# A Mamba and mixture-of-experts block on eight cores: products over 64 or 16 partitions padded to 128, and TensorE's order at four waits

## The chip, the cores and the metric
The kernel runs on all 8 cores of one Trainium2 chip. Each core computes one of the 8 sequences on its own; there is no exchange between them. The metric is the device time of the slowest core in microseconds (us), the median of several runs.

## What is computed
For each sequence, x of 512 tokens x 256:

```
x = x + layernorm(mamba(layernorm(x)))
x = x + layernorm(ffn(layernorm(x)))
mamba: z, xBC, dt = split(u @ W_in)        W_in 256 x 1156, z 512, xBC 640, dt 4 heads
    xBC = silu(causal_conv4(xBC) + b);  x 4 heads x 128, B and C 64 wide, shared by the heads
    h_t = exp(A dt_t) h_(t-1) + dt_t B_t x_t ;  y_t = C_t h_t + D x_t   (done in chunks)
    y = rmsnorm(y * silu(z)) * norm_w ; return y @ W_out
ffn: probs = softmax(h @ router_w.T) of 16 experts, top 4, renormalised -> comb
    routed = sum_e comb_e * ((silu(h @ w_gate_e) * (h @ w_up_e)) @ w_down_e)     176 wide each
    shared = (silu(h @ sh_gate) * (h @ sh_up)) @ sh_down                         704 wide
    return routed + sigmoid(h @ sh_gate_w) * shared
```

All is float32. Most large products are done with each operand split into a high and a low part of the fp32r type and three products (high x high, high x low, low x high; `three`, L1082).

## The kernel before
Tokens are cut into 4 chunks of 128 (q = 0 to 3). Each engine has its list of work written out by hand; semaphores connect the lists, and each engine takes its instructions strictly in that order.

**Input.** TensorE projects BC (channels of B and C, on partitions 0 to 63 and 64 to 127), dt, the four heads of x, then the four heads of z (`project`, loop at about L1194). ScalarE starts each convolution (`conv_start`), VectorE adds the three older taps, ScalarE applies SiLU: `silu_b` to bc_act (64 partitions), `silu_c` twice, to the lower and the upper half of c_act, `silu_x(h)`, `silu_z(h)`. After z of head 0, TensorE turns B into token order (L1201, 64 rows), which ScalarE copies to b_tok. After z of head 1 it forms the scores C.B (L1208, 64 rows) and `log_decay(0)`.

**Scan.** For each chunk: `turn_x` transposes x, `scan_inside` multiplies with the decayed scores `mix`, `next_state` forms the chunk's state (output of 64 columns), and for q of 1 and more `scan_carried` adds the part that comes from the state: for each of the four heads one product `carried(q, h)` of 64 rows (L1224), heads 0 and 1 on partitions 0 to 63, heads 2 and 3 on 64 to 127. In between stands another piece of work (`meanwhile`) and a wait for `lower_rows_done`. VectorE makes its operand `ce` (`decay_c`, L794) from the started decay in PSUM and c_act, 128 x 256. Then VectorE adds the skip (`skip_path`), gates with z (`gate`, to yg), TensorE projects out (`project_out`, L1284) and sums squares; the norms follow on VectorE and GpSimd (`out_stats`, `residual`, `norm_stats`, `normalise`). VectorE's list (from `scale_x(0)` on) interleaves all of this. `turn_x2` transposes the normed tokens, ScalarE makes the high part of xt (`high_x2`), VectorE the low part (`low_x2`, L882).

**Feed-forward steps.** 34 steps s: the 6 shared chunks for the first half of the tokens, the same for the second half, then 22 routed chunks c = 6 to 27 for all tokens. `up(s)` forms gate (6 products) and up (6 products), `down(s - 2)` follows. The sixth shared chunk is only half filled (`is_half`, s = 5 and 11): its gate and up share one product, and its down step uses one product over 128 rows with the high and low part of the hidden values stacked (L1374), and one over 64 rows with the low weights (L1375). `up(0)` waits for the low part of xt, forms gate, waits for `mix_done` and `bw_done`, forms up; `rest_of_scan` (scan_carried(3), the last output projections and sums) follows it. The weights of a chunk are loaded by the sync queue (`load_raw`), split by ScalarE (`high_weights`, L558) and GpSimd (`low_weights`, L401), some steps ahead of use.

**Router.** `route` forms the logits, `turn_logits` turns them between gate and up of s = 6, VectorE does the softmax and top 4 between the hidden steps, TensorE turns `comb` in s = 10, ScalarE copies it to comb_hi and comb_t (`turn_comb`), VectorE makes comb_lo (L973), and TensorE spreads the first expert's row over all partitions by two products over 16 rows (`spread_first`, L1406 and L1407, after s = 11). The sync queue waits for comb_t, stores it, and loads `spread` for the later chunks (`load_spread`), then goes on with the weights from chunk 9.

GpSimd sets constants at the start (L353 to L362) before its first work, the power for the input norm (L374). TensorE keeps itself busy meanwhile with products on constants (L1098), which wait for `constants_set`.

## Time and profile before

| | us |
|---|---|
| median of 3 runs (lowest to highest) | 182.59 (182.45 to 182.88) |
| the profiled execution, its own time | 182.94 |
| its span, slowest core (all cores) | 181.2 (180.1 to 181.2) |
| TensorE busy | 170.5 |
| VectorE, ScalarE, GpSimd busy | 109.0, 90.8, 83.3 |

The span runs from a core's first to its last instruction; times in the rows are counted from its start. PE is TensorE, DVE VectorE, ACT ScalarE, POOL GpSimd, SPq the sync engine's queue. A product's operand form, as 64x128, gives partitions and columns. A busy time of a product includes its way through the array, in which the next has already begun: the distance of the starts tells what it costs. The TensorE clock was granted at 0.997 on average on this core. A product of two float32 operands is two instructions (passes) in the trace, a product of fp32r or a transpose is one.

### The profile page before, as it was taken

How to read it: one execution, taken by the hardware profiler on the slowest of the kernel's cores; microseconds unless marked ns; L12 is line 12 of the kernel's file. 1: busy time of each engine (PE TensorE's matmuls, PEld its weight loads, DVE VectorE, ACT ScalarE, POOL GpSimd, SP SyncE). 2: the span in 40 equal slices, each digit the busy share in tenths (PEclk: the TensorE clock that was granted, in tenths of full speed). 3: DMA queues.
4: the chain of work that ended last, by engine and by line, in shares of the span. 5: the costliest groups of instructions: out<-in, count | busy, mean ns of one | idle time of the engine just before them, and what ended most of it. 6: DMA issues, size and time to landing. Idle time of an engine off the chain costs nothing.

```text
span 181.2 us, 2886 instructions; the slowest of 8 cores (180.1 to 181.2 us)
## 1 busy us (share of the span) xinstructions
PE 170.5 (94%) x1021; PEld 145.8 (80%) x1021; DVE 109.0 (60%) x247; ACT 90.8 (50%) x161; POOL 83.3 (46%) x77
## 2 busy tenths in 40 slices
PE   5899998998999999999999999999999999999970
PEld 4577677896789988988788888888888888888860
DVE  0569997678758469656357754554444554554473
ACT  3375999663733644583256454444444444443321
POOL 3295599746668400174255644444444444440011
PEclk9999999999999999999999999999999999999998
DMA  5880800002333310014758699677676797430003
GB/s 137 176 233 19 220 25 0 2 0 87 101 51 87 113 64 0 5 40 118 260 142 183 187 162 173 166 197 211 148 159 161 157 127 107 131 66 0 0 0 116
DMA packets 11215, 19.61 MB, mean 108 GB/s; under 512 B 1840, under 2 KB 4784, under 8 KB 11200
## 3 DMA queue, kind: packets, MB, share of 16 engines
q1 hardware_dynamic: 10768, 19.27, 44.9%
q10 hardware_dynamic: 432, 0.15, 0.4%
q8 instruction: 8, 0.13, 0.3%
q14 instruction: 7, 0.06, 0.1%
HBM read 18.86 MB, written 0.56 MB: 107 GB/s over the span
## 4 chain that ended last, share of the span: by engine, by line
PE 79%; DVE 6%; DMA 5%; ACT 3%; issue 2%; SPq 1%; POOLq 1%; DVEq 0%; POOL 0%
PE bank L1084 16%; PE bank L1086 15%; PE bank L1085 15%; PE bank L1377 6%; PE bank L1379 6%; PE bank L1378 6%; DMA win_raw<-in_W_in 5%; PE bank L1284 4%; PE bank L1224 2%; DVE conv L726 1%; PE bank L1239 1%; DVE win_hi L706 1%; PE bank L1267 1%; PE bank L1166 1%; PE bank L1219 1%
## 5 line engine op out<-in xcount | busy, mean ns | idle before, releaser
L401 POOL TENSOR_TENSOR w_lo<-win_raw,w_hi 128x768 fp32r<-128x768 f32 x15 | 27.7, 1848 | 35.6 <-ACT w_hi L558 35.0
L619 ACT ACTIVATE seg_hi<-bank 128x512 fp32r<-128x512 f32 (+2 forms) x34 | 17.8, 523 | 43.0 <-DVE bank L998 43.0
L401 POOL TENSOR_TENSOR win_lo<-win_raw,win_hi 128x768 fp32r<-128x768 f32 (+1 forms) x13 | 23.4, 1804 | 25.3 <-ACT win_hi L558 24.7
L1011 DVE TENSOR_TENSOR seg_lo<-bank,seg_hi 128x512 fp32r<-128x512 f32 (+1 forms) x32 | 19.4, 607 | 16.8 <-ACT seg_hi L619 16.5
L995 DVE TENSOR_TENSOR weighted<-bank,spread 128x512 f32<-128x512 f32 x22 | 15.2, 692 | 23.1 <-ACT bank L609 23.0
L1084 PE MATMUL bank<-xt_hi,win_hi 128*128 128x512 f32 (+1 forms) x76 | 28.1, 370 | 0.0
L1086 PE MATMUL bank<-xt_hi,win_lo 128*128 128x512 f32 (+1 forms) x76 | 27.8, 366 | 0.0
L1085 PE MATMUL bank<-xt_lo,win_hi 128*128 128x512 f32 (+1 forms) x76 | 27.6, 363 | 0.0
L1084 PE MATMUL bank<-xt_hi,w_hi 128*128 128x512 f32 (+1 forms) x72 | 26.2, 365 | 0.4 <-DVE xt_lo L882 0.4
L1085 PE MATMUL bank<-xt_lo,w_hi 128*128 128x512 f32 (+1 forms) x72 | 25.7, 357 | 0.0
L1086 PE MATMUL bank<-xt_hi,w_lo 128*128 128x512 f32 (+1 forms) x72 | 25.7, 357 | 0.0
L998 DVE TENSOR_TENSOR bank<-weighted,bank 128x512 f32<-128x512 f32 (+2 forms) x34 | 20.4, 601 | 6.1 <-ACT weighted L607 3.0
L609 ACT ACTIVATE bank<-bank 128x512 f32<-128x512 f32 x22 | 12.8, 584 | 12.1 <-PE bank L1086 12.1
L1377 PE MATMUL bank<-w_hi,seg_hi 128*128 128x256 f32 x60 | 17.0, 284 | 0.0
L1379 PE MATMUL bank<-w_hi,seg_lo 128*128 128x256 f32 x60 | 16.9, 281 | 0.0
L1378 PE MATMUL bank<-w_lo,seg_hi 128*128 128x256 f32 x60 | 16.8, 280 | 0.0
L1086 PEld LDWEIGHTS bank<-xt_hi,win_lo 128*128 128x128 f32 x76 | 14.3, 188 | 2.6
L1085 PEld LDWEIGHTS bank<-xt_lo,win_hi 128*128 128x128 f32 x76 | 14.3, 188 | 2.0
L1084 PEld LDWEIGHTS bank<-xt_hi,win_hi 128*128 128x128 f32 x76 | 14.3, 188 | 2.0
L1084 PEld LDWEIGHTS bank<-xt_hi,w_hi 128*128 128x128 f32 x72 | 13.6, 188 | 2.8 <-issue 0.9
L1086 PEld LDWEIGHTS bank<-xt_hi,w_lo 128*128 128x128 f32 x72 | 13.6, 188 | 2.1
L1085 PEld LDWEIGHTS bank<-xt_lo,w_hi 128*128 128x128 f32 x72 | 13.5, 188 | 1.6
(198 smaller groups left out, 345.9 us busy)
## 6 DMA issues: line engine op xcount, KB each, us to landing
win_raw<-in_moe SPq DMA_DIRECT2D x27, 384.0 KB, 4.4
spread<-comb_scratch SPq DMA_DIRECT2D x7, 256.0 KB, 7.7
spread<-comb_scratch SPq DMA_DIRECT2D x4, 224.0 KB, 4.4
spread<-comb_scratch SPq DMA_DIRECT2D x4, 192.0 KB, 6.3
spread<-comb_scratch SPq DMA_DIRECT2D x4, 160.0 KB, 5.1
x_in<-in_x SPq DMA_DIRECT2D x2, 256.0 KB, 4.3
win_raw<-in_W_in SPq DMA_DIRECT2D x2, 256.0 KB, 7.6
win_raw<-in_W_in SPq DMA_DIRECT2D x1, 512.0 KB, 8.9
```

Source lines behind the costliest of these rows:

```text
L401: nc.gpsimd.tensor_tensor(w_lo[slot_of(c)][:, w_cols(c)], raw[c % RAW_SLOTS][:, w_cols(c)], f32(w_hi[slot_of(c)][:, w_cols(c)]), ALU.subtr ...
L609: nc.scalar.activation(p_g[b][:], p_g[b][:], ACT.Silu).then_inc(sem("silu_g_done"), 1)
L619: nc.scalar.activation(h_hi[s % H_SLOTS][rows, cols], hidden_bank(s)[rows, cols], ACT.Copy).then_inc(sem("h_hi_done"), 1)
L995: nc.vector.tensor_tensor(weighted[b][:], p_g[b][:], spread[r % SPREAD_SLOTS][:], ALU.mult).then_inc(sem("weighted_done"), 1)
L998: nc.vector.tensor_tensor(hidden_bank(s)[rows, cols], weighted[b][rows, cols], hidden_bank(s)[rows, cols], ALU.mult).then_inc(sem("hidden_ ...
L1011: nc.vector.tensor_tensor(dst, hidden_bank(s)[rows, cols], f32(h_hi[s % H_SLOTS][rows, cols]), ALU.subtract).then_inc(sem("h_lo_done"), 1)
L1084: nc.tensor.matmul(dst, lh, rh, start=start, stop=False)
L1085: nc.tensor.matmul(dst, lh, rl, start=False, stop=False)
L1086: return nc.tensor.matmul(dst, ll, rh, start=False, stop=stop)
L1377: nc.tensor.matmul(dst, hh[:, tokens(q)], hi, start=(s == (0, EARLY)[q // PAIR] and q % PAIR == 0), stop=False, skip_group_check=True)
L1378: nc.tensor.matmul(dst, hh[:, tokens(q)], lo, start=False, stop=False, skip_group_check=True)
L1379: last = nc.tensor.matmul(dst, hl[:, tokens(q)], hi, start=False, stop=(s in (EARLY - 1, FIRST_ROUTED - 1, len(STEPS) - 1)), skip_group_ch ...
```

## The change
- bc_act gets 128 partitions (SiLU of B and C together, C in rows that meet zeros). c_act becomes [128, 2, 512] with zeros where its half has no rows; comb_hi, comb_lo and first_expert get 128 partitions. GpSimd sets the zeros (c_act, comb_hi, comb_lo, first_expert) behind `constants_set`, ahead of its first power, where first_expert stood ahead of `constants_set` before.
- `ce` becomes [128, 2, 2, 128], twice as many elements, half of them zero. `carried(q, g)` is two products over 128 rows and 256 columns instead of four over 64 rows and 128 columns. `scan_carried` has no `meanwhile` and no `lower_rows_done` any more.
- The scores, the transposes of B (now 128 columns each), the spread product and the low weights' product of the half steps (L1375) run over 128 rows.
- TensorE's order: the transposes of B stand behind z of head 1, directly ahead of the scores; log_decay(2) stands behind scan_carried(1); scan_carried(2) ahead of log_decay(3); in step 0 the four up products on the high part of xt come first, ahead of the wait for its low part, and the two on the low part behind the gate products. ScalarE's silu_z(1) moves ahead of silu_x(1).

```diff
@@ -184,8 +184,8 @@
-        bc_act = alloc("bc_act", [STATE, SEQ])
-        c_act = alloc("c_act", [P, SEQ])
+        bc_act = alloc("bc_act", [P, SEQ])
+        c_act = alloc("c_act", [P, 2, SEQ])
@@ -201,7 +201,7 @@
-        ce = [alloc(f"ce{i}", [P, 2, P]) for i in range(2)]
+        ce = [alloc(f"ce{i}", [P, 2, 2, P]) for i in range(2)]
@@ -227,9 +227,9 @@
-        comb_hi = alloc("comb_hi", [EXPERTS, SEQ], F32R)
-        comb_lo = alloc("comb_lo", [EXPERTS, SEQ], F32R)
-        first_expert = alloc("first_expert", [EXPERTS, P], F32R)
+        comb_hi = alloc("comb_hi", [P, SEQ], F32R)
+        comb_lo = alloc("comb_lo", [P, SEQ], F32R)
+        first_expert = alloc("first_expert", [P, P], F32R)
@@ -354,14 +354,18 @@
-                nc.gpsimd.memset(f32(first_expert[:]), 0.0)
-                nc.gpsimd.memset(f32(first_expert[0:1, :]), 1.0)
+                nc.gpsimd.memset(c_act[:], 0.0)
+                nc.gpsimd.memset(f32(comb_hi[:]), 0.0)
+                nc.gpsimd.memset(f32(comb_lo[:]), 0.0)
+                nc.gpsimd.memset(f32(first_expert[:]), 0.0).then_inc(sem("pads_set"), 1)
+                pool.wait_ge(sem("pads_set"), 1)
+                nc.gpsimd.memset(f32(first_expert[0:1, :]), 1.0)
@@ -515,11 +519,11 @@
-                nc.scalar.activation(bc_act[0:STATE, :], conv[0:STATE, BC, :], ACT.Silu).then_inc(sem("silu_b_done"), 1)
+                nc.scalar.activation(bc_act[:], conv[:, BC, :], ACT.Silu).then_inc(sem("silu_b_done"), 1)
-                    nc.scalar.activation(c_act[half * STATE:(half + 1) * STATE, :], conv[STATE:P, BC, :], ACT.Silu).then_inc(sem("silu_c_done"), 1)
+                    nc.scalar.activation(c_act[half * STATE:(half + 1) * STATE, half, :], conv[STATE:P, BC, :], ACT.Silu).then_inc(sem("silu_c_done"), 1)
@@ -540,10 +544,10 @@
-                nc.scalar.activation(b_tok[:], p_btok[:, 0:QS * STATE].rearrange("p (q n) -> p q n", q=QS), ACT.Copy).then_inc(sem("b_tok_done"), 1)
+                nc.scalar.activation(b_tok[:], p_btok[:].rearrange("p (q n) -> p q n", q=QS)[:, :, 0:STATE], ACT.Copy).then_inc(sem("b_tok_done"), 1)
+                silu_z(1)
-                silu_z(1)
@@ -630,7 +634,7 @@
-                    nc.scalar.activation(comb_hi[:], p_comb[0:EXPERTS, :], ACT.Copy).then_inc(sem("comb_hi_done"), 1)
+                    nc.scalar.activation(comb_hi[0:EXPERTS, :], p_comb[0:EXPERTS, :], ACT.Copy).then_inc(sem("comb_hi_done"), 1)
@@ -791,7 +795,7 @@
-                    nc.vector.tensor_tensor(ce[q % 2][:], started, c_act[:, tokens(q)].unsqueeze(1).to_broadcast([P, 2, P]), ALU.mult).then_inc(sem("ce_done"), 1)
+                    nc.vector.tensor_tensor(ce[q % 2][:], started.unsqueeze(2).to_broadcast([P, 2, 2, P]), c_act[:, :, tokens(q)].unsqueeze(1).to_broadcast([P, 2, 2, P]), ALU.mult).then_inc(sem("ce_done"), 1)
@@ -970,7 +974,7 @@
-                    nc.vector.tensor_tensor(comb_lo[:], p_comb[0:EXPERTS, :], f32(comb_hi[:]), ALU.subtract).then_inc(sem("comb_lo_done"), 1)
+                    nc.vector.tensor_tensor(comb_lo[0:EXPERTS, :], p_comb[0:EXPERTS, :], f32(comb_hi[0:EXPERTS, :]), ALU.subtract).then_inc(sem("comb_lo_done"), 1)
@@ -1194,18 +1198,17 @@
-                    if h == 0:
+                    if h == 1:
-                            last = nc.tensor.transpose(p_btok[:, q * STATE:(q + 1) * STATE], bc_act[0:STATE, tokens(q)], ident[0:STATE, 0:STATE])
+                            last = nc.tensor.transpose(p_btok[:, tokens(q)], bc_act[:, tokens(q)], ident[:])
-                    if h == 1:
-                            last = nc.tensor.matmul(p_cb[:, tokens(q)], bc_act[0:STATE, tokens(q)], c_act[0:STATE, tokens(q)], start=True, stop=True)
+                            last = nc.tensor.matmul(p_cb[:, tokens(q)], bc_act[:, tokens(q)], c_act[:, 0, tokens(q)], start=True, stop=True)
@@ -1219,9 +1222,11 @@
-                def carried(q, h):
+                def carried(q, g):
-                    return nc.tensor.matmul(p_y[c][:, h * P:(h + 1) * P], state[state_rows(h), h % 2, :], ce[c][state_rows(h), h % 2, :], start=False, stop=True, skip_group_check=True)
+                    pair = p_y[c][:].rearrange("p (j g l) -> p g j l", j=2, g=2)[:, g]
+                    return nc.tensor.matmul(pair, state[:, g, :], ce[c][:, g], start=False, stop=True, skip_group_check=True)
@@ -1243,17 +1248,12 @@
-                def scan_carried(q, meanwhile=None):
+                def scan_carried(q):
-                    carried(q, 1).then_inc(sem("lower_rows_done"), 1)
-                    if meanwhile:
-                        meanwhile()
-                    pe.wait_ge(sem("lower_rows_done"), q)
-                    carried(q, 2)
-                    carried(q, 3).then_inc(sem("y_filled"), 1)
+                    carried(q, 1).then_inc(sem("y_filled"), 1)
@@ -1309,7 +1309,8 @@
-                scan_carried(1, lambda: log_decay(2))
+                scan_carried(1)
+                log_decay(2)
@@ -1318,8 +1319,9 @@
+                scan_carried(2)
-                scan_carried(2, lambda: log_decay_from_start(3))
+                log_decay_from_start(3)
@@ -1331,6 +1333,22 @@
+                    def up_high_first():
+                        pe.wait_ge(sem("x2_hi_done"), 1)
+                        pe.wait_ge(sem("mix_done"), QS - 1)
+                        pe.wait_ge(sem("bw_done"), QS - 1)
+                        for k in range(KD):
+                            for w in (hi, lo):
+                                nc.tensor.matmul(p_u[b][:, cols], w[:, U_OFF + k * P:U_OFF + (k + 1) * P], xt_hi[:, k, cols], start=(k == 0 and w is hi), stop=False, skip_group_check=True)
+                    def up_low_last():
+                        for k in range(KD):
+                            last = nc.tensor.matmul(p_u[b][:, cols], hi[:, U_OFF + k * P:U_OFF + (k + 1) * P], xt_lo[:, k, cols], start=False, stop=(k == KD - 1), skip_group_check=True)
+                        return last
+                    if s == 0:
+                        up_high_first()
@@ -1349,13 +1367,13 @@
+                    if s == 0:
+                        up_low_last().then_inc(sem("u_filled"), 1)
+                        return
-                    elif s == 1:
+                    else:
-                    else:
-                        pe.wait_ge(sem("mix_done"), QS - 1)
-                        pe.wait_ge(sem("bw_done"), QS - 1)
@@ -1372,7 +1390,7 @@
-                            last = nc.tensor.matmul(dst, hh[:, tokens(q)], lo, start=False, stop=True, skip_group_check=True)
+                            last = nc.tensor.matmul(dst, h_hi[s % H_SLOTS][:, tokens(q)], w_lo[slot_of(c)][:, D_OFF:D_OFF + D_MODEL], start=False, stop=True, skip_group_check=True)
```

## Rows read from the trace of the kernel before

**Rows 1.** The page: its head and busy times.
```profile
span 181.2 us, 2886 instructions; the slowest of 8 cores (180.1 to 181.2 us)
...
PE 170.5 (94%) x1021; PEld 145.8 (80%) x1021; DVE 109.0 (60%) x247; ACT 90.8 (50%) x161; POOL 83.3 (46%) x77
```

**Rows 2.** Waits of TensorE: us in total, times, longest.
```profile
PE bank L1166 <- DVE x L850: 0.5, 1, 0.5
...
PE bank L1084 <- DVE xt_lo L882: 0.4, 1, 0.4
```

**Rows 3.** Timeline of TensorE, 22 to 39 us: start, duration, line, operands.
```profile
22.49 0.39 PE L1086 MATMUL bank<-xt_hi,win_lo 128*128 128x512 f32 x1
22.81 1.16 PE L1208 MATMUL bank<-c_act,bc_act 64*128 64x128 f32 x8
23.89 0.50 PE L1166 MATMUL bank<-seg_hi,later_r 128*128 128x512 f32 x1
24.23 0.39 PE L1167 MATMUL bank<-seg_lo,later_r 128*128 128x512 f32 x1
...
31.90 1.06 PE L1239 MATMUL bank<-mix,xs 128*128 128x128 f32 x8
...
34.83 3.72 PE L1284 MATMUL bank<-w_o,yg 128*128 128x256 f32 x16
```

**Rows 4.** Timeline of TensorE at the half step's down products.
```profile
69.47 0.28 PE L1374 MATMUL bank<-win_hi,seg_hi 128*128 128x256 f32 x1
...
70.83 0.28 PE L1085 MATMUL bank<-xt_lo,w_hi 128*128 128x256 f32 x1
```

**Rows 5.** Timeline of TensorE around the spread product.
```profile
78.97 0.28 PE L1379 MATMUL bank<-win_hi,seg_lo 128*128 128x256 f32 x1
...
80.17 0.39 PE L1085 MATMUL bank<-xt_lo,w_hi 128*128 128x512 f32 x1
```

**Rows 6.** Timeline of VectorE and ScalarE, 23 to 27 us.
```profile
23.45 2.70 DVE L726 SCALAR_TENSOR_TENSOR conv<-bank,small,conv 128x510 f32<-128x510 f32 x4
...
25.89 1.14 ACT L533 ACTIVATE conv<-conv 128x512 f32<-128x512 f32 x2
```

**Rows 7.** Timeline of VectorE and TensorE, 46 to 54 us.
```profile
46.45 0.69 DVE L882 TENSOR_TENSOR xt_lo<-bank,xt_hi 128x512 fp32r<-128x512 f32 x1 [0.78 <-ACT xt_hi L576]
...
48.17 0.42 DVE L794 TENSOR_TENSOR ce<-bank,c_act 128x256 f32<-128x256 f32 x1
...
48.57 0.68 DVE L821 TENSOR_TENSOR yg<-bank,gate_z 128x512 f32<-128x512 f32 x1
...
50.28 3.81 PE L1284 MATMUL bank<-w_o,yg 128*128 128x256 f32 x16
...
51.29 0.69 DVE L821 TENSOR_TENSOR yg<-bank,gate_z 128x512 f32<-128x512 f32 x1
```

**Rows 8.** Timeline of GpSimd, 0 to 7 us.
```profile
0.74 0.53 POOL L353 MEMSET seg_hi<- 128x512 f32 x1 [0.29 <-POOLq L1490]
...
6.55 0.70 POOL L374 TENSOR_TENSOR rs<-ve,power 128x2 f32<-128x2 f32 x1 [4.37 <-DVE ve L686]
```

**Rows 9.** Timeline of all engines, 74 to 92 us.
```profile
74.70 0.22 DVE L969 TENSOR_TENSOR comb<-picked,rkept 128x64 f32<-128x64 f32 x1
...
76.94 0.57 ACT L634 ACTIVATE comb_t<-bank 16x512 f32<-16x512 f32 x1
...
78.14 0.67 DVE L973 TENSOR_TENSOR comb_lo<-bank,comb_hi 16x512 fp32r<-16x512 f32 x1
...
80.89 3.22 SPq L318 DMA_DIRECT2D win_raw<-in_moe  x3
...
88.38 0.85 ACT L558 ACTIVATE win_hi<-win_raw 128x768 fp32r<-128x768 f32 x1 [3.86 <-DMA win_raw<-in_moe]
...
89.30 1.85 POOL L401 TENSOR_TENSOR win_lo<-win_raw,win_hi 128x768 fp32r<-128x768 f32 x1 [5.54 <-ACT win_hi L558]
...
91.81 0.40 PE L1084 MATMUL bank<-xt_hi,win_hi 128*128 128x512 f32 x1
```

## The prediction

> **What bounds the kernel now.** I read the engines' busy time first: TensorE is busy 170.5 of 181.2 us [rows 1]. The profiled execution took 182.94 us, 1.7 more than its span, and it is 0.35 above the median of 182.59; all times below are places in its span, and the difference is taken off the median at the end. Then TensorE's waits: within the work there are few and all lie ahead of 48 us, the longest are 0.5 and 0.4 us [rows 2]. From 54 us to the tail TensorE is back to back, so there each instruction less counts, unless TensorE then runs into something that it has until now just missed. That is the question of this case, so I followed the other engines' chains as well: through the scan (28 to 54 us) and from the router to the first routed steps (67 to 92 us).
>
> **What a switch of height costs.** A product over 64 partitions between products over 128 shows up in the starts, not as a wait. A 512-column product starts at 22.49; the steady distance of such products is 0.23, so 22.72 would be next, but the 64-row group starts at 22.81: 0.09 late. Its 8 passes take 1.08 us to the next start, while 8 passes of the same size over 128 rows last 1.06 with the 0.275 of the last one's tail, so 0.112 apart, 0.90 for 8: 0.18 too much. The 128-row product behind it takes 0.34 to the next start, not 0.23: 0.11 [rows 3]. The sum is 0.39 for in and out, some 0.19 a switch.
> The half steps agree. From 69.47 to 70.83 five starts follow each other that alternate between 128 and 64 rows; at the 0.118 of a 256-column product they would need 0.59, they take 1.36: 0.77 lost to four switches [rows 4]. There are two such down steps (s = 5 and 11), 1.55 us together. The 16-row pair: 78.97 to 80.17 is 1.20, against 0.118 + 3 x 0.231 = 0.81: 0.39 [rows 5].
>
> **The edits on TensorE, by themselves.** The score products of 64 rows: 0.39 less. The products on the carried state: before, 8 passes of 128 columns at 0.112 = 0.90 a chunk; after, 4 passes of 256 columns, which by the output projection (16 passes in 3.7 us) are 0.216 each = 0.86 [rows 3]. So their arithmetic stays and only the switches go: four in chunk 1, three in chunk 2 (one exit leads into a 64-column product, which costs its own), four in chunk 3, some 2.1 us with the small wait on lower_rows_done. Transposes of B: 4 at 0.109 for 4 at 0.062, 0.2 more, two switches less. In all about 2.5 us of TensorE ahead of 54 us, and 1.55 + 0.39 = 1.94 behind it; with the waits that the new order covers (0.5 + 0.4, and some 0.3 at the transposes of B) 5.6 us in all. This is the ceiling, and I don't expect it.
> As a check from the other side: the Trainium skill, TensorE: Matmul & The Clock Gate, "Part 3: Packing small matmuls", says that products over few rows in different row groups run side by side, so that padding would throw half of the array away. If that held here, padding the carried products would cost up to 0.45 us a chunk. The trace does not agree for this kernel: the passes over 64 rows start 0.11 apart, one after the other.
>
> **Ahead of the scan.** ScalarE and VectorE set the pace. TensorE gains 0.9 by 24 us, but the third gate product waits for b_tok, the fourth for the convolution. What counts is the chain of ScalarE: four convolution passes of VectorE end at 26.15 [rows 6], and silu_x(2) and (3) only end at 27.03, since silu_z(1) (0.58) stood ahead of them. With silu_z(1) earlier, silu_x(3) starts at 26.18 and ends at 26.80: 0.23 gained for the table load, the decays, the first mix and the scan. The memsets on GpSimd are hidden: 512 columns cost 0.53 there, the new ones have some 2200 columns, at most 2.5 us from 2.2 to 4.7, and the next work waits until 6.55 [rows 8]. Not hidden they would cost at most these 2.5.
>
> **The scan.** scan_inside(1) starts at 31.90 and the first output projection at 34.83 [rows 3], 2.93 later. After: 0.90 inside, 0.86 carried, 0.55 log_decay(2) = 2.31. So the projection starts 0.62 + 0.23 = 0.85 earlier. All up to the statistics of VectorE shifts by that. Now the price: ce is computed with twice the elements. The trace has 128x256 at 0.42 and a 128x512 product out of PSUM at 0.69 [rows 7]: 0.27 more each (bounds: 0, if the zeros were free, and 0.42, if it doubled). I take 0.27. ce(1) is off the path: TensorE takes the state in only after scan_inside(1). ce(2) stands ahead of residual(0) in VectorE's order, so the norm of the first half gains 0.85 - 0.27 = 0.58. scan_carried(2) now runs ahead of log_decay(3), TensorE needs ce(2) at 40.4, when it is just there, and the wait of 0.5 for x1 goes; but next_state(2) behind it waits for bw(2) on VectorE some 0.65. The gain goes into this new wait. The low part of xt then ends at 46.5, not 47.14: 0.62.
> The first shared step fills its 0.4 of wait with four 256-column products (0.47) that only need the high part. But behind the low part stand, on VectorE, skip_path(2), carry_on(2), ce(3) at 48.17, yg(2) until 49.25, then hidden(0), its low part, skip_path(3) and yg(3) until 51.98 [rows 7]. It is one chain with hardly a gap, and it gains 0.62 - 0.27 = 0.35. TensorE, ready for scan_carried(3) at 47.7, waits for ce(3) until 48.3, and after project_out(2) (50.28 before, of 1.8 us [rows 7]) it waits for yg(3) until 51.7. Before, it came at 52.11, just 0.1 after yg(3). So of over 3 us of TensorE work and waits ahead of 54 us, 0.35 arrive: VectorE becomes the bound of the scan. Bounds: 0.05 (ce at twice 0.42) and 0.9 (ce at no more than before).
>
> **The router and the routed steps.** The logits turn 0.35 earlier. From there VectorE does the router between hidden steps without idle time worth mentioning, down to comb at 74.70; ScalarE follows with comb_t at 76.94, the sync queue stores it, loads four spreads and then issues the weights of chunk 9 at 80.89. ScalarE sits idle 3.86 us for that transfer and starts its high part at 88.38; GpSimd's low part is done at 89.30 + 1.85 = 91.15 (as is the hidden product of the step before), and TensorE's up step of that chunk starts at 91.81 [rows 9]. This chain has no TensorE work on its path: 91.15 stays as far behind the logits as it was, whatever TensorE saves. TensorE saves 0.77 + 0.39 + 0.77 = 1.94 between these two points, and has 0.66 less some 0.1 for the semaphore = 0.55 of slack. So 0.55 of 1.94 arrive and 1.4 turn into waits, for comb_lo ahead of the spread product and for the weights at the up step of chunk 9. From there on the step is TensorE's again and all moves together.
> Sum for this execution: 0.35 + 0.55 = 0.9. The slack of 0.66 belongs to the slowest core, where the transfer came late; the spans go from 180.1 to 181.2 [rows 1], and another core that ends last has a little more slack. I take 1.0: 182.59 - 1.0 = **181.6 us**.
>
> **The rivals.** (1) Anchors as above, 60%: 0.5 to 1.6 gained, 181.0 to 182.1. (2) The transfers come earlier, or are not late on the core that ends last, so that all of the 1.94 arrives: 0.35 + 1.94 = 2.3, 180.3; for it speaks that the wait is a DMA's landing, which varies, against it that it is one queue and that 1.4 has to come from somewhere. 18%. (3) VectorE doesn't bind the scan, and the 0.85 reaches 54 us with more: 0.85 + 0.4 + 1.94 and up to 5.6, 177.0 to 179.4. Against it stand the rows of VectorE. 5%. (4) No change: the chain of chunk 9 lands later and ce costs more; within 0.2% (0.37 us, what a measurement tells from no change). 9%. (5) Slower: the four-dimensional ce with two repeated operands is the bound. It stands twice in VectorE's chain (chunks 2 and 3). At a cost x the front gains 0.89 - 2(x - 0.42), and 0.55 comes later, so the kernel is slower from x = 1.14; at 1.4, twice a 512-column product, it would lose 0.5: 183.1. The router's products with repeated operands show no such slowness. 8%.
> **Numbers.** Faster 0.83, same 0.09, slower 0.08. Range 180.0 to 182.6: it takes (1) whole, most of (2) and of (4).
>
> **What would show it.** Right: all products over 64 and 16 rows gone (the 8-row and 36-row transposes stay), no start 0.09 late around them; ce at 0.69; new waits of TensorE, on bw(2), ce(3) and yg(3), and one of up to 1 us before the up step of chunk 9, with ScalarE still waiting some 3.5 us for the weights. Wrong: if up steps of chunk 9 begin without wait (then rival 2), if TensorE shows no waits between 42 and 52 us (rival 3), if ce is over 1.1 us (rival 5).

## The result, and the profile after

The changed kernel takes 180.85 us (median of 6 runs, 180.68 to 181.75), the kernel before on the same chip 182.55 (182.45 to 183.09). The ratio is 0.991, with a 95% interval of 0.9886 to 0.9934: 1.7 us faster, where 1.0 was forecast. The profiled execution took 180.82 us, its span is 179.0.

The page of the changed kernel, its head, its busy times and the shares of the chain that ended last:

```profile
span 179.0 us, 2864 instructions; the slowest of 8 cores (178.3 to 179.0 us)
...
PE 167.3 (93%) x1009; PEld 144.6 (81%) x1009; DVE 109.1 (61%) x247; ACT 90.7 (51%) x161; POOL 85.4 (48%) x80
...
PE 59%; DVE 11%; DMA 9%; ACT 6%; issue 6%; SPq 3%; POOL 2%; DVEq 1%; POOLq 1%; ACTq 0%
```

TensorE is busy 3.2 us less than before, with 12 instructions less [rows 1], but the span is only 2.2 us shorter. VectorE and ScalarE work as long as before. The rest of TensorE's gain must therefore be in waits, and they are there. The waits of TensorE in the changed kernel, core 4 (waiting line, what ended the wait, us in total, times, longest):

```profile
PE bank L1301 <- DVE xs L770: 0.9, 1, 0.9
PE bank L1284 <- DVE yg L825: 0.6, 1, 0.6
...
PE bank L1229 <- DVE ce L798: 0.5, 1, 0.5
...
PE bank L1267 <- DVE bw L787: 0.4, 1, 0.4
PE bank L1424 <- DVE comb_lo L977: 0.3, 1, 0.3
```

The two waits of [rows 2], for x and for xt_lo, are gone. Five others have come, all of them for VectorE: four in the scan and one at the spread product.

The scan of the changed kernel, timeline of TensorE on core 4 (start, duration, line, product, in brackets the wait ahead of it):

```profile
39.74 1.13 PE L1229 MATMUL bank<-ce,state 128*128 128x256 f32 x4
...
42.30 0.67 PE L1267 MATMUL bank<-xs,bw 128*64 128x128 f32 x8 [0.44 <-DVE bw L787]
...
43.86 0.66 PE L1301 MATMUL bank<-ident,xn 128*128 128x128 f32 x4 [0.90 <-DVE xs L770]
...
47.64 1.13 PE L1229 MATMUL bank<-ce,state 128*128 128x256 f32 x4 [0.50 <-DVE ce L798]
48.61 1.89 PE L1284 MATMUL bank<-w_o,yg 128*128 128x256 f32 x8
51.12 1.97 PE L1284 MATMUL bank<-w_o,yg 128*128 128x256 f32 x8 [0.62 <-DVE yg L825]
```

And VectorE on the same core:

```profile
45.18 0.69 DVE L886 TENSOR_TENSOR xt_lo<-bank,xt_hi 128x512 fp32r<-128x512 f32 x1 [0.78 <-ACT xt_hi L580]
...
46.90 0.68 DVE L798 TENSOR_TENSOR ce<-bank,c_act 128x512 f32<-128x512 f32 x1
47.57 0.68 DVE L825 TENSOR_TENSOR yg<-bank,gate_z 128x512 f32<-128x512 f32 x1
...
50.28 0.69 DVE L825 TENSOR_TENSOR yg<-bank,gate_z 128x512 f32<-128x512 f32 x1
```

These answer to [rows 7]. The new ce has 512 columns and takes 0.68 us for 0.42. The output projection, one unbroken piece of 16 passes before, is cut in two at 50.5, since its second half now catches up with VectorE's yg.

The half step's down products, timeline of TensorE on core 4, which answers to [rows 4]:

```profile
68.47 0.28 PE L1392 MATMUL bank<-win_hi,seg_hi 128*128 128x256 f32 x1
68.59 0.28 PE L1393 MATMUL bank<-win_lo,seg_hi 128*128 128x256 f32 x1
68.70 0.28 PE L1392 MATMUL bank<-win_hi,seg_hi 128*128 128x256 f32 x1
68.82 0.28 PE L1393 MATMUL bank<-win_lo,seg_hi 128*128 128x256 f32 x1
68.94 0.28 PE L1088 MATMUL bank<-xt_hi,w_hi 128*128 128x256 f32 x1
69.06 0.28 PE L1089 MATMUL bank<-xt_lo,w_hi 128*128 128x256 f32 x1
```

All starts are 0.12 apart, where two of the four down products used to be 64 rows high. From the first of them to the second product behind them it is 0.59 us; the same stretch took 1.36 before [rows 4].

From the router to the up step of chunk 9, all engines of core 4, to be held against [rows 9]:

```profile
73.71 0.22 DVE L973 TENSOR_TENSOR comb<-picked,rkept 128x64 f32<-128x64 f32 x1
...
75.80 0.57 ACT L638 ACTIVATE comb_t<-bank 16x512 f32<-16x512 f32 x1
...
77.01 0.67 DVE L977 TENSOR_TENSOR comb_lo<-bank,comb_hi 16x512 fp32r<-16x512 f32 x1
...
77.83 0.47 PE L1424 MATMUL bank<-comb_hi,first_expert 128*128 128x512 f32 x1 [0.32 <-DVE comb_lo L977]
...
81.00 1.84 SPq L318 DMA_DIRECT2D win_raw<-in_moe  x3
...
86.58 0.85 ACT L562 ACTIVATE win_hi<-win_raw 128x768 fp32r<-128x768 f32 x1 [3.34 <-DMA win_raw<-in_moe]
```

ScalarE starts chunk 9's high part 1.8 us earlier, 0.8 of it when both are counted from the logits' turning. The queue issued the weights no earlier: here the three issues took 1.84 us instead of 3.22, and the weights landed sooner behind them. On core 2 it went the other way, 87.33 where it was 86.13 before. Core 2 before, timeline of ScalarE:

```profile
86.13 0.84 ACT L558 ACTIVATE win_hi<-win_raw 128x768 fp32r<-128x768 f32 x1 [2.49 <-DMA win_raw<-in_moe]
```

and after, timeline of all engines:

```profile
87.33 0.85 ACT L562 ACTIVATE win_hi<-win_raw 128x768 fp32r<-128x768 f32 x1 [4.27 <-DMA win_raw<-in_moe]
88.26 1.83 POOL L405 TENSOR_TENSOR win_lo<-win_raw,win_hi 128x768 fp32r<-128x768 f32 x1 [5.96 <-ACT win_hi L562]
90.27 0.47 PE L1088 MATMUL bank<-xt_hi,win_hi 128*128 128x512 f32 x1 [0.79 <-DVE bank L1002]
```

The wait of 0.79 is put down to VectorE, but what ends just ahead of 90.27 is GpSimd's low part: 88.26 + 1.83 = 90.09. It is the transfer of chunk 9 that TensorE waits for, through ScalarE and GpSimd.

Single places differ by core, so I cut the span at marks that each core has and took the mean over the eight cores (us; the marks: the end of VectorE's last convolution pass; the start of ScalarE's first decay, the exponential of what TensorE's log_decay made, 28.34 on core 4 before; the end of yg(3); the first transpose of the logits; the start of chunk 9's up step; the start of the last up step):

| | conv → decay | decay → yg(3) | yg(3) → logits | logits → chunk 9 up, by core | chunk 9 up → last up |
|---|---|---|---|---|---|
| before | 2.19 | 23.64 | 14.88 | 24.95 on all | 75.98 |
| after | 1.98 | 23.35 | 14.89 | 23.90 (23.61 to 24.57) | 75.99 |
| gained | 0.21 | 0.29 | 0 | 1.05 (0.38 to 1.34) | 0 |

With 0.17 us by which the last convolution pass ended earlier, these make up the 1.71 us between the mean spans (180.53 and 178.82). In other executions of kernels of either form that pass ended, as a mean over the cores, anywhere between 25.3 and 25.7, so I count the 0.17 as chance and not as the change's. Everything is gained in three places, and from chunk 9 on nothing more: there the means of the two kernels agree to 0.02 us.

### The profile page after: what moved, and what is told of

Read it like the earlier page. It is cut to its first block, busy times and chain, and to the rows that moved or that the text cites. A ratio compares the mean times of both kernels' runs of the same rounds, so it can differ in the third digit from the quotient of the medians.

```text
span 179.0 us, 2864 instructions; the slowest of 8 cores (178.3 to 179.0 us)
## 1 busy us (share of the span) xinstructions
PE 167.3 (93%) x1009; PEld 144.6 (81%) x1009; DVE 109.1 (61%) x247; ACT 90.7 (51%) x161; POOL 85.4 (48%) x80
## 4 chain that ended last, share of the span: by engine, by line
PE 59%; DVE 11%; DMA 9%; ACT 6%; issue 6%; SPq 3%; POOL 2%; DVEq 1%; POOLq 1%; ACTq 0%
PE bank L1088 12%; PE bank L1090 12%; PE bank L1089 12%; PE bank L1395 6%; PE bank L1396 5%; PE bank L1397 5%; DMA win_raw<-in_W_in 5%; DMA win_raw<-in_moe 3%; PE bank L1284 3%; DVE bank L1002 2%; SPq L336 2%; DVE conv L730 1%; ACT conv L496 1%; DVE seg_lo L1015 1%; PE bank L1244 1%
## 5 line engine op out<-in xcount | busy, mean ns | idle before, releaser
L405 POOL TENSOR_TENSOR win_lo<-win_raw,win_hi 128x768 fp32r<-128x768 f32 (+1 forms) x13 | 23.5, 1806 | 24.5 <-ACT win_hi L562 23.9
L1088 PE MATMUL bank<-xt_hi,w_hi 128*128 128x512 f32 (+1 forms) x70 | 25.4, 362 | 0.0
L1090 PE MATMUL bank<-xt_hi,w_lo 128*128 128x512 f32 (+1 forms) x70 | 25.1, 359 | 0.0
L1089 PE MATMUL bank<-xt_lo,w_hi 128*128 128x512 f32 (+1 forms) x70 | 25.1, 359 | 0.0
```

Source lines behind the costliest of these rows:

```text
L405: nc.gpsimd.tensor_tensor(w_lo[slot_of(c)][:, w_cols(c)], raw[c % RAW_SLOTS][:, w_cols(c)], f32(w_hi[slot_of(c)][:, w_cols(c)]), ALU.subtr ...
L1088: nc.tensor.matmul(dst, lh, rh, start=start, stop=False)
L1089: nc.tensor.matmul(dst, lh, rl, start=False, stop=False)
L1090: return nc.tensor.matmul(dst, ll, rh, start=False, stop=stop)
```

## The experiments

**Theories.** A: the savings of TensorE behind 54 us arrive only down to a floor, and the floor is set by a chain that doesn't speed up with TensorE, the landing of chunk 9's weights, which differs by core. In the scan VectorE bounds, and ce's price takes back part of the gain. B: all of TensorE's savings there arrive and the rest is chance. The first four runs test these.

**Half step put back.** The changed kernel with only the half step's low product on 64 rows again:

```
-                            last = nc.tensor.matmul(dst, h_hi[s % H_SLOTS][:, tokens(q)], w_lo[slot_of(c)][:, D_OFF:D_OFF + D_MODEL], ...)
+                            last = nc.tensor.matmul(dst, hh[:, tokens(q)], lo, ...)
```

> The changed kernel, with the low weights' product of the two half steps over 64 rows again. TensorE then has 2 x 0.77 = 1.55 us more, four switches in each half step. Theory (the chain of the weights of chunk 9 holds the up step of that chunk): in the changed kernel TensorE waits there; mean distance from the logits' turning to that up step is 24.0 with, 24.95 without the whole change, so undoing 1.55 of 1.94 fills the wait first and costs only the rest: 0.4 to 0.9 us, and the up step of chunk 9 begins 24.5 to 24.9 behind the logits. Rival (TensorE sets the end throughout): 1.5 us slower.

Measured: 182.7 us, ratio to the kernel before 1.0011 (1.0002 to 1.002). The distance from the logits to chunk 9's up step is 24.58 on all cores, within the 24.5 to 24.9 that A expected. The time is not the one that belongs to it: in the scan, and on cores 4 and 5 also at the end, TensorE ran at a lower granted clock; on that below. Read by the distance alone, the half steps bring 24.58 - 23.90 = 0.68 of the 1.05 of the full change.

**Half step alone.** The kernel before with that one product over all rows:

```
-                            last = nc.tensor.matmul(dst, hh[:, tokens(q)], lo, ...)
+                            last = nc.tensor.matmul(dst, h_hi[s % H_SLOTS][:, tokens(q)], w_lo[slot_of(c)][:, D_OFF:D_OFF + D_MODEL], ...)
```

> The kernel before, with the padded product in the two half steps alone. Both theories: 0.77 less in each half step, the starts there 0.12 apart. Theory of the chain: the low weights of chunk 9 come 0.6 to 2 us (1.2 in the mean) ahead of its up step, so of 1.55 some 0.6 to 1.2 arrive, with a wait of TensorE at the up step of chunk 9 on some cores: 0.5 to 0.7% faster. Rival: all 1.55, 0.85% faster.

Measured: 181.57 us, 0.9951 (0.9936 to 0.9966), 0.9 us faster. The scan is as before (23.64), the distance to chunk 9 is 24.09, 0.86 less, out of 1.55 us that the two half steps save on TensorE. B's 1.55 falls. One line is half of the whole change's gain. The waits of TensorE on core 6 show where the rest went; the first of these two stands at chunk 9's up step:

```profile
PE bank L1084 <- DVE bank L998: 0.3, 1, 0.3
...
PE bank L1406 <- DVE comb_lo L973: 0.3, 1, 0.3
```

**Chunk 9's weights ahead of the spreads.** In the sync queue the weights of chunk 9 stood behind a wait for the stored combination weights and behind four loads of it. Here they are issued ahead of that wait:

```
                 sp.dma_start(comb_dram, comb_t[:])
+                load_raw(W_SLOTS + RAW_SLOTS)
                 sp.wait_ge(comb_stored, ...)
...
-                    if W_SLOTS + RAW_SLOTS + r < CHUNKS:
+                    if 0 < r < CHUNKS - W_SLOTS - RAW_SLOTS:
```

> The changed kernel, with the load of the weights of chunk 9 issued directly behind the store of comb, ahead of the four spread loads, instead of behind them. Theory: the transfer lands 2 to 4 us earlier, ScalarE no longer waits 3 us for it, the wait at the up step of chunk 9 goes, and the rest of the 1.94 us arrives: 0.7 to 1.1 us faster than the changed kernel. The spread of the first chunks lands later, at 86 to 88, still ahead of its use. Rival (the wait is by something else, or TensorE paces all): no change within 0.2.

Measured: 181.76 us, 0.9957 (0.9941 to 0.9972); this run too had the lower clock, on cores 0 to 3. The distance is 23.61 on all cores, without spread: the floor. The expectation missed: 0.7 to 1.1 us were to come and the distance gained 0.29. The low weights of chunk 9 are ready 20.03 us behind the logits, 3.5 earlier than in the changed kernel (23.56 on average), and TensorE uses of that only what leads down to the floor. What stops it there is nearer.

**ce at its old size.** The changed kernel with ce computed for one of its two halves only, the carried products reading zeros in the other (so half of the carried contribution is left out; GpSimd sets both ce buffers to zero at the start):

```
-                    nc.vector.tensor_tensor(ce[q % 2][:], started.unsqueeze(2)..., c_act[:, :, tokens(q)]..., ALU.mult)
+                    nc.vector.tensor_tensor(ce[q % 2][:, :, 0, :], started, c_act[:, 0, tokens(q)]..., ALU.mult)
```

> The changed kernel, with VectorE computing only the 256 columns of ce that belong to the first pair of heads (the other half stays zero, so the part of the state in two of the four heads is left out). Its cost falls from 0.68 to 0.41 each. Theory (VectorE bounds the scan): ce of chunks 2 and 3 stand in its chain, the last gate of the scan comes 0.45 to 0.55 us earlier and the kernel is 0.45 to 0.55 us faster, as the router's chain moves with it. Rival (TensorE's own work bounds the scan): no change within 0.1.

Measured: 181.37 us, 0.9939 (0.9927 to 0.9951), again with the lower clock on cores 0 to 3. On cores 4 to 7, which have the full clock again before the scan begins, it takes 22.82 us, 0.53 less than 23.35: twice 0.27, as A expected. The time of the whole kernel can't be held against the 0.45 to 0.55 expected, for the clock. ce by tile, instruction durations in ns, first place and last; the changed kernel:

```profile
L798 DVE TENSOR_TENSOR ce<-bank,c_act x3: 681/682/684, 30.4 to 46.9; 128x512 f32<-128x512 f32 x3
```

and the one with the small ce, core 5:

```profile
L800 DVE TENSOR_TENSOR ce<-bank,c_act x3: 415/418/419, 30.0 to 46.3; 128x256 f32<-128x256 f32 x3
```

What VectorE is spared in the chunks 2 and 3 goes straight through to the end of the scan. That VectorE binds there is thereby shown. The distance to chunk 9 stays (24.11, 23.58 to 25.08).

**A lower clock that the prediction did not have.** In the profiled executions of three of these four kernels TensorE's granted clock fell to 0.81 of full speed (2.4 GHz), from about 21 us on. The half step alone, whose front was that of before, kept 1.00 on the same chip. It is no matter of one execution: the mean clock of cores 0 to 3 was 0.977 to 0.986 in each of the 24 executions of the three kernels with the new front, and 0.992 or more in each of the 17 of the kernel before and the 6 of the half step alone. Core 1, the window from 23 to 35 us (its length, then busy time and count for PE, PEld, DVE, ACT and POOL, the granted clock, the DMA share, GB/s), half step put back:

```profile
23.00:35.00 12.00, 11.99 (x66) 10.10 (x66) 9.93 (x19) 10.56 (x16) 11.34 (x13) 0.81 0.00 1
```

half step alone, on the front of before:

```profile
23.00:35.00 12.00, 11.54 (x72) 9.37 (x72) 9.11 (x18) 10.41 (x15) 11.19 (x13) 1.00 0.00 1
```

The stretch lasted 15.1 us on cores 0 to 3 and 4.1 to 4.7 on cores 4 to 7; in the profile of the half step put back, cores 6 and 7 had it for 23.0 us from 8 us on, and cores 4 and 5 a second time at the end. It adds 1.2 to 1.4 us to the scan on cores 0 to 3: 24.5 to 24.7 instead of 23.35, and 24.0 to 24.2 instead of 22.82 with the small ce. Two theories: C1, the new place of B's transposes closes a pause of TensorE ahead of the scan (in the half step alone, core 1, it waits 0.30 us for them at 20 us); C2, the padded products draw more. The Trainium skill, TensorE: Matmul & The Clock Gate, "Part 1", tells of a peak-current limiter that takes a whole die to 13/16 of the clock once three of its cores run dense matmuls, and holds it there while the load lasts. The rows agree in the level, 0.81. They don't agree in the hold: full speed came back after 4 to 23 us, long before the matmuls ended, and on cores 4 to 7 the length differed between two pairs of cores.

One row speaks against C2. In the run with the weights first, the clock of cores 4 to 7 fell 0.03 to 0.9 us before their first padded product, the transposes of B. Core 4, the columns as above, then TensorE:

```profile
20.30:21.10 0.80, 0.80 (x4) 0.61 (x4) 0.58 (x2) 0.78 (x2) 0.80 (x2) 0.81 0.97 319
```

```profile
21.17 0.70 PE L1206 MATMUL bank<-ident,bc_act 128*128 128x128 f32 x4
```

On that die the padded products can't have started it. The stretches that began at 8 us neither theory explains.

The next four kernels went to another chip, to tell C1 from C2 and to split the front's gain.

**The changed kernel again.**

> The changed kernel itself, run beside the next three. In the three runs with the new front so far, TensorE's granted clock fell to 0.81 at 21 us for 15 us on some cores and the scan took 1.2 us longer there; in the kernel before, the padded half steps alone and the first run of the changed kernel it did not. Theory A (the denser front brings the clock down, on some chips): 0.81 between 21 and 36 us here too if this chip does it at all, time 181.2 to 182.0 where it does, 180.8 where not. Theory B (it is the single execution): either, with nothing common among the kernels.

Measured: 181.15 us, 0.9918 (0.9906 to 0.9931), the first measurement once more. The clock is 1.00. Core 0, the same columns:

```profile
21.50:36.00 14.50, 13.96 (x85) 11.42 (x85) 12.94 (x23) 13.79 (x23) 13.70 (x15) 1.00 0.01 2
```

The half step put back, on the chip before, had 0.81 in this window.

**B's transposes early again.** The changed kernel with the transposes of B in their old place, still over 128 rows:

```
-                    if h == 1:
+                    if h == 0:
                         pe.wait_ge(sem("silu_b_done"), 1)
                         ...
+                    if h == 1:
                         pe.wait_ge(sem("silu_c_done"), 1)
```

> The changed kernel with the padded transposes of B back behind z of head 0, where TensorE waits 0.3 us for them. Theory A1 (the clock falls at 21 us because TensorE runs without any pause from 13 us on): the pause is back, the granted clock stays at 1.0 as in the kernel before, and where the changed kernel has the low clock this one is faster by 0.5 to 1 us; else it is the same within 0.1, as ScalarE sets the start of the scan. Theory A2 (the padded products draw the clock down): 0.81 here as well.

Measured: 180.91 us, 0.9904 (0.989 to 0.9918); mean span 178.57 against 178.56 of the kernel above. The new place of the transposes is worth nothing. On the clock it tells nothing, since it stayed at 1.00 on this chip for all four kernels.

**The order alone.** The kernel before with only the new order: B's transposes at h = 1, silu_z(1) ahead of silu_x(1), the carried products ahead of the next log_decay, the high part first in the first shared step; all heights as before.

```
-                scan_carried(1, lambda: log_decay(2))
+                scan_carried(1)
+                log_decay(2)
...
+                scan_carried(2)
                 log_decay(3)
-                scan_carried(2, lambda: log_decay_from_start(3))
+                log_decay_from_start(3)
```

> The kernel before with the new order alone, at all four waits and silu_z(1) on ScalarE, no product padded, ce of 256 columns. Theory (VectorE and ScalarE bound the front, ce costs 0.27 twice): the order brings 0.2 ahead of the scan and, as ce is small, up to 0.6 in the scan; the logits turn 0.5 to 0.8 us earlier against the first decay of before, all of it reaches the end: 0.3 to 0.45% faster at full clock. The distance from the logits to the up step of chunk 9 stays 24.95. Theory A1 lets the clock fall here too on some chips, A2 not.

Measured: 182.18 us, 0.9979 (0.9971 to 0.9988), 0.4 us or 0.21% faster, where 0.3 to 0.45% was expected. Of this, 0.21 us is ScalarE's order (2.19 to 1.98), and the scan gives only 0.08 (23.64 to 23.56), where up to 0.6 was expected. Its TensorE, core 4:

```profile
31.54 1.47 PE L1223 MATMUL bank<-ce,state 64*128 64x128 f32 x8
32.95 0.50 PE L1166 MATMUL bank<-seg_hi,later_r 128*128 128x512 f32 x1
```

Without the padding the carried products have a wait between their row groups (`lower_rows_done`). With log_decay(2) no longer in between, it stands bare: 1.41 us from the first start to that of the product behind them, where the padded ones need 0.97 (47.64 to 48.61 above). So the first output projection starts 6.52 us behind ScalarE's first decay, against 6.49 before, and 5.77 in the changed kernel.

**The padding alone.** The changed kernel with the four places of order put back.

> The changed kernel with the old order: transposes of B behind z of head 0, log_decay(2) and (3) ahead of the carried products (whole, not between them), up(0) and silu_z(1) as before. All products padded. Theory: behind the logits the same 24.0 in the mean to the up step of chunk 9, so 0.9 us gained there; ahead, no gain at silu_z(1), the padding's gain in TensorE is eaten by ce on VectorE: 0 to 0.3. 0.5 to 0.65% faster than before. Clock: A1 says 1.0, A2 0.81 at 21 us.

Measured: 181.11 us, 0.9937 (0.9916 to 0.9958), 0.63% faster where 0.5 to 0.65 was expected. The scan takes 23.42 (0.22 gained). Padding gives 0.22 and order 0.08 in the scan, both together 0.29: they add up. So do the times: 0.9937 x 0.9979 is 0.9916, and the whole change measured 0.9918 on this chip. The wait of [rows 2] for x is back and longer, since TensorE comes earlier to it (waits of TensorE, core 4):

```profile
PE bank L1170 <- DVE x L854: 0.8, 1, 0.8
...
PE bank L1088 <- DVE xt_lo L886: 0.4, 1, 0.4
```

**What sets the floor?** Of TensorE's 1.94 us between the logits and chunk 9, 24.95 - 23.61 = 1.34 arrive even with the weights there in time. Theory D1: the missing 0.6 is the spread product's wait for comb_lo on VectorE. D2: VectorE's hidden products bound each step by now. If D1 holds, comb_lo earlier gives 24.95 - 1.94 = 23.01. The last four kernels shared a third chip.

**Chunk 9's weights first, again** (the edit of the third run).

> The same kernel as e3 (changed kernel, weights of chunk 9 loaded ahead of the spreads). Theory: 23.6 from the logits to the up step of chunk 9 on every core, against 23.6 to 24.6 in the changed kernel; at full clock 180.3 to 180.7 us, 1.0 to 1.2% faster than before. If this chip brings the clock to 0.81 at 21 us as in e3, 181.5 to 182.

Measured: 180.41 us, 0.9891 (0.9877 to 0.9906), clock 1.00, distance 23.61 on all cores. Without the low clock it takes 1.35 us less than the same kernel on the first chip. In the sync queue of core 4, the weights now go ahead of the spreads:

```profile
77.19 0.34 SPq L318 DMA_DIRECT2D win_raw<-in_moe  x1
77.81 1.73 SPq L337 DMA_DIRECT2D spread<-comb_scratch  x4
```

and in TensorE's waits the 0.3 for comb_lo stays.

**comb_lo ahead of the hidden product as well.** VectorE computes comb_lo before the hidden product of its step, not after it:

```
-                before = {EARLY: centre}
-                during = {EARLY: best, EARLY + 1: softmax, EARLY + 2: choose, EARLY + 4: split_comb}
+                before = {EARLY: centre, EARLY + 4: split_comb}
+                during = {EARLY: best, EARLY + 1: softmax, EARLY + 2: choose}
...
+                    dve.wait_ge(sem("comb_t_done"), 1)
```

> As e9, and VectorE makes comb_lo ahead of the hidden product of that step (once comb_t has been read), in idle time, instead of behind it. Theory: the 0.6 us between 23.6 and the 23.0 that TensorE's work alone would need (24.95 - 1.94) is the wait of the spread product for comb_lo; it shrinks by 0.5: 23.0 to 23.2 on every core, 0.4 to 0.5 us faster than e9. Rival (the wait is for comb_t, or the rest is TensorE's own): 23.6 stays.

Measured: 180.05 us, 0.9871 (0.9856 to 0.9885). The distance is 23.08 on all cores, beside the 23.01 that D1 gives. Counted from the logits, comb_lo starts 0.54 us earlier than in the changed kernel, and the spread product no longer waits. VectorE, core 4:

```profile
76.05 0.68 DVE L979 TENSOR_TENSOR comb_lo<-bank,comb_hi 16x512 fp32r<-16x512 f32 x1 [1.32 <-ACT comb_t L639]
```

TensorE around the spread product, core 4, the changed kernel:

```profile
77.22 0.28 PE L1397 MATMUL bank<-win_hi,seg_lo 128*128 128x256 f32 x1
77.83 0.47 PE L1424 MATMUL bank<-comb_hi,first_expert 128*128 128x512 f32 x1 [0.32 <-DVE comb_lo L977]
```

and this one:

```profile
76.81 0.28 PE L1399 MATMUL bank<-win_hi,seg_lo 128*128 128x256 f32 x1
76.92 0.42 PE L1426 MATMUL bank<-comb_hi,first_expert 128*128 128x512 f32 x1
```

From the last down product to the first spread product it is 0.61 us there and 0.11 here, though the list of waits puts only 0.32 down to comb_lo: the starts tell the price. D1 holds, D2 falls: 1.87 of the 1.94 us arrive.

**And B's transposes early again** (the edit of the sixth run on top).

> As e10, with the padded transposes of B back behind z of head 0. At full clock the same as e10 within 0.1. On a chip that brings the clock down at 21 us in e9 and e10: stays at 1.0 by theory A1 (the missing pause is the cause), so 0.5 us or more faster than e10; 0.81 too by A2.

Measured: 179.99 us, 0.9865 (0.9848 to 0.9883), distance 23.08. As above within the measurement. These two are the fastest kernels of this study, 1.3 to 1.35% under the kernel before and, by the ratios, 0.4 to 0.45% under the changed one.

**Chunk 9's weights first on the kernel before.**

> The kernel before, with the weights of chunk 9 loaded ahead of the spreads, nothing else. Theory: there the low weights of chunk 9 were ready 0.7 to 2 us ahead of their use, so an earlier transfer changes nothing: 24.95 from the logits to that up step, same time within 0.1%. Rival (the late transfer cost the kernel before something too): 0.3 us or more faster.

Measured: 182.4 us, 0.9997 (0.9988 to 1.0005). The low weights are ready 20.30 us behind the logits instead of 23.61, and the up step starts at 24.95 as ever. The transfer was not late before; it became late when TensorE got faster.

## Why the prediction was right, and where it missed

*The forecast* was faster, 181.6 us (180.0 to 182.6); 180.85 came, in the range and in direction. The case of the anchors, put at 0.5 to 1.6 gained, came out as 1.7 in the median, just past its end. Its mechanisms are in the trace, but two of its terms were too small: of the 0.7 us beyond the forecast 0.17 is the scan, 0.40 the stretch from the router to chunk 9, and 0.17 the input's landing, which is chance.

*The price of a switch of height.* 0.77 for a half step's four switches [rows 4]. After: the same stretch takes 0.59 for 1.36, with no start late. Right. The four padded carried passes take 0.97 (47.64 to 48.61), a little more than the 0.86 costed.

The prediction's check against the Trainium skill (TensorE: Matmul & The Clock Gate, "Part 3: Packing small matmuls") does not decide what it claims. The page speaks of products in different row groups. The 64-row passes that the prediction found 0.11 apart are the scores, all on the same 64 partitions, and the carried products of the kernel before keep their two row groups apart by the wait on `lower_rows_done`. So padding lost nothing against this kernel, but whether the carried products without that wait would run side by side, and beat the padded ones, no run here shows.

*ScalarE's order*: 0.23 forecast, 0.21 measured, and 0.21 again with the order alone. *GpSimd's memsets* stay hidden on their engine, but not by much. Timeline of GpSimd, core 4 of the changed kernel:

```profile
1.96 0.95 POOL L363 MEMSET c_act<- 128x1024 f32 x1
...
4.04 0.20 POOL L368 MEMSET first_expert<- 1x128 f32 x1
5.17 0.70 POOL L378 TENSOR_TENSOR rs<-ve,power 128x2 f32<-128x2 f32 x1 [0.94 <-DVE ve L690]
```

The prediction took 2.5 us of work against an idle time that lasted until 6.55 [rows 8]; in this execution the input was there at 5.17, and of the cover 0.94 us is left.

*The scan.* ce was put at 0.69 and takes 0.68. The new waits for bw(2) (0.65 forecast, 0.44), for ce(3) (0.6; 0.50) and for yg(3) (0.62) are where they were named; that for the xs of turn_x2 (0.90) was not named. The scan's term, though, was 0.12 us (0.35 for the front less ScalarE's 0.23) and measured 0.29. The mis-sized step is VectorE's chain down to the low part of xt, put at 0.62 - 0.23 = 0.39 and shortened by 0.55 (18.80 to 18.25 behind ScalarE's first decay, mean of the cores). What it hangs on is TensorE's way to next_state(1), which was put 0.62 shorter, the gain up to the first output projection, and became 0.81 shorter (10.94 to 10.13 behind the same mark). Behind the low part of xt the loss of 0.27 to ce(3) came as said (0.55 - 0.27 = 0.28). The run with the small ce confirms the account.

*Router to chunk 9.* Here lies most of the miss. The prediction let 0.55 of 1.94 arrive; 1.05 did. The step that failed is the one that took the slack of 0.66 us from one execution of one core as the cores' common limit. That the landing differs by core it knew, and from there it took 0.1 more. But the trace of before already had the answer. In it chunk 9's low weights are ready 22.93 to 24.29 us behind the logits, 23.61 on average, and core 4, on which the 0.66 was read, is the latest of the eight. In the changed kernel a core that waits for them starts the up step some 0.16 us behind them. With that, and with the floor of 23.61, the eight cores of before give 1.05 on average (an estimate), which is what was measured.

Nor does a core keep its place: core 2 was the earliest before and is the latest after. The rows of after give 0.38 on the core with the latest transfer and 1.34 where it was early, and still the spans of cores 0, 2, 4 and 5 lie within 0.1 us of each other, though they gained 1.05, 0.38, 1.30 and 1.18 here: the input's landing and the tail differ by as much. No single core's slack stands for the kernel. The second part of the step, that the rest turns into waits for comb_lo and for the weights, was right in kind: 0.6 us to comb_lo, 0.3 to the weights on average. The wait ahead of chunk 9's up step that was to show it is there on five cores (0.16 to 0.96 us beyond the floor); on cores 3, 4 and 6 there is next to none, which the prediction had named as a sign of rival 2, though that rival did not come. The two runs with the weights first and with comb_lo early take these waits back one after the other (24.95, 23.90, 23.61, 23.08).

*The rivals.* All of the 1.94 arriving: no, until two more waits are removed. VectorE not binding the scan: no, the small ce shows that it binds. Slower by ce at 1.14 us or more: no, ce takes 0.68. The low clock, with which the changed kernel less its half steps was as slow as the kernel before (1.0011), was no rival in the prediction at all.

*What stays open.* Why the clock fell. The front is involved: three kernels with the new front had it in all their executions, two with the old front on the same chip in none. The padded products did not start it on cores 4 to 7 of the run with the weights first. That the missing pause did is not shown, as the runs meant to tell the two apart fell on chips where the clock was 1.00 for every kernel. The changed kernel itself was not run on the chip with the low clock.

## What to carry to other kernels

A short product among full ones costs at its neighbours' starts and not in its own duration, so look at the distances of starts around each change of height; where the small product's rows can be padded with zeros at no time of its own, padding gave back about 0.19 us a switch here. What other engines pay for the padding (ce, 0.27 us each) goes off it where they bind. When the bounding engine gets faster, measure first how far behind it each chain that it does not drive is (a transfer late in an in-order queue, a small product on VectorE), on all cores and not on the slowest alone: these slacks and not the savings limit the gain. A fix that is worth nothing before the change (the weights first, 0.9997) can be worth 0.2 to 0.3% after it, so try such fixes again behind each gain.

## What the runs showed of the hardware that was not expected

TensorE's granted clock stood at 0.81 for 4 to 23 us in the midst of kernels whose mean clock hardly shows it: the cores of the run with the weights first on the first chip (median of each die):

```profile
die 0 (median of its cores): 179.4 us, clock 0.979
die 1 (median of its cores): 178.4 us, clock 0.993
```

The same kernel on another chip ran at 1.00 and took 180.41 us for 181.76. A kernel can thus pay on one chip what it doesn't on another, and only the clock of each window shows it. In the run with the half step put back, two cores also fell to it at the end (core 4):

```profile
158.00:179.00 21.00, 17.54 (x96) 15.72 (x95) 11.15 (x26) 5.91 (x11) 3.45 (x3) 0.81 0.07 21
```

Their up steps from chunk 9 to the last took 77.08 us for 75.98.

A product of VectorE out of PSUM with two four-dimensional operands, in each of which a dimension is repeated, cost what a plain one of 512 columns does: 0.68 us (ce beside yg).
